# One core, three stages touched: attention frees score banks singly and runs new orders, the window layers divide probabilities in place, the last stage gets prefetched loads

**Trace summary.** One profiled execution on the slowest core, in us unless ns is written; L12 is line 12 of the kernel. 1 busy time (PEld: TensorE's weight loads), 2 busy tenths in 40 slices (PEclk: granted clock), 3 DMA queues, 4 the chain that ended last, 5 costly groups with the idle time before them and its releaser, 6 DMA issues. The chain is left out here.

```text
span 4645.2 us, 91631 instructions
## 1 busy us (share of the span) xinstructions
PE 4369.1 (94%) x31896; PEld 2946.2 (63%) x31896; DVE 3573.4 (77%) x7559; ACT 2972.8 (64%) x6873; POOL 1393.7 (30%) x1940
## 2 busy tenths in 40 slices
PE   8699999999999999599999999999999999999977
PEld 7534444443444443388888788877888887877857
DVE  7588888888888886477777777777777777777836
ACT  2157777777777778366666666665666666666632
POOL 3112222222222122333343433333333433333300
PEclk9779999999999999799999999999999999999988
DMA  8823344333333330200000000010100000000008
GB/s 297 262 42 58 66 93 82 62 63 54 62 69 66 73 71 16 79 15 24 19 24 19 24 19 24 19 46 20 67 24 19 24 19 24 19 24 15 19 14 289
DMA packets 196608, 270.02 MB, mean 58 GB/s; under 512 B 79056, under 2 KB 130128, under 8 KB 195408
## 3 DMA queue, kind: packets, MB, share of 16 engines
q1 hardware_dynamic: 196176, 264.40, 22.1%
HBM read 158.38 MB, written 105.38 MB: 57 GB/s over the span
## 5 line engine op out<-in xcount | busy, mean ns | idle before, releaser
L727 ACT ACTIVATE a_pt<-a_ring 128x512 f32<-128x512 f32 (+3 forms) x2560 | 1172.4, 544 | 372.3 <-PE a_ring L851 355.7
L778 DVE TENSOR_REDUCE a_mx<-a_ring 128x2 f32<-128x1024 f32 (+3 forms) x1096 | 1134.1, 1064 | 214.3 <-PE a_ring L865 115.5
L851 PE MATMUL a_ring<-a_qs,a_ks 49*128 49x512 f32 (+3 forms) x2560 | 562.9, 445 | 69.6 <-DVE a_mx L778 31.3
L1144 POOL TENSOR_TENSOR l_rn<-l_ssm,l_half 128x8 f32<-128x8 f32 x256 | 419.2, 1638 | 650.6 <-DVE l_ssm L1397 650.6
L889 PE MATMUL a_ot<-a_pt,a_vt 128*32 128x512 f32 (+3 forms) x5120 | 608.8, 555 | 2.0 <-ACT a_os L733 1.5
L865 PE MATMUL a_ring<-a_ks,a_qs 48*128 48x512 f32 (+3 forms) x2560 | 554.8, 427 | 54.4 <-DMA a_ks<-qk_d 34.9
L1243 ACT ACTIVATE l_pr<-l_pr,l_negm 128x256 f32<-128x256 f32 (+1 forms) x1024 | 503.2, 497 | 116.3 <-DVE l_negm L1449 115.8
L851 PEld LDWEIGHTS a_ring<-a_qs,a_ks 49*128 49x128 f32 x2560 | 249.8, 187 | 441.1 <-ACT a_pt L727 252.0
L666 POOL TENSOR_TENSOR a_gate<-a_gate 128x1 f32<-128x1 f32 x512 | 98.9, 193 | 1251.5 <-ACT a_pt L727 1237.6
L865 PEld LDWEIGHTS a_ring<-a_ks,a_qs 48*128 48x128 f32 x2560 | 258.3, 193 | 330.0 <-ACT a_pt L727 140.6
L1151 POOL TENSOR_TENSOR l_work<-l_work,l_rot 128x512 f32<-128x512 f32 x256 | 340.1, 1334 | 392.7 <-DVE l_work L1405 392.7
(11 more groups left out here) (167 smaller groups left out, 9089.1 us busy)
## 6 DMA issues: line engine op xcount, KB each, us to landing
qk_d<-p_parts SPq DMA_DIRECT2D x16, 2048.0 KB, 9.9
a_qs<-qk_d SPq DMA_DIRECT2D x192, 128.0 KB, 6.9
a_ks<-qk_d SPq DMA_DIRECT2D x192, 128.0 KB, 9.3
l_rot<-rot_s SPq DMA_DIRECT2D x32, 512.0 KB, 3.9
x_d<-l_dx SPq DMA_DIRECT2D x32, 512.0 KB, 2.7
l_xt<-x_d SPq DMA_DIRECT2D x24, 513.0 KB, 4.9
p_x_in<-x SPq DMA_DIRECT2D x16, 512.0 KB, 8.4
x_d<-p_xt SPq DMA_DIRECT2D x16, 512.0 KB, 4.7
```

The lines of the kernel that those rows point to most:

```text
L727: act.activation(pt[:, (g * STEPS + s) % NPT, 2 * piece + f, q0:CHUNK], bank("step", g, k, f)[:, q0:CHUNK], ACT.Exp).then_inc(exp_done.sem, 1)
L778: r = dve.tensor_reduce(mx[:, pr, :, t, kc], ring[:, banks[0]:banks[1] + 1, 0:w], AX.X, ALU.max)
L851: pe.matmul(bank("step", g, k, f)[:, q0:CHUNK], ks[rows, g % NSLOT, piece, kt * P:(kt + 1) * P], qs[rows, g % NSLOT, piece, c * CHUNK + q0 ...
L1144: pool.tensor_tensor(out=rn[:, a * HEADS:(a + 1) * HEADS], in0=ssm[:, a * HEADS:(a + 1) * HEADS], in1=half[:, 0:HEADS], op=ALU.pow).then_i ...
```

**Starting point.**

| What | Value |
|---|---|
| device time, median of 3 | 4646.29 us |
| the profiled execution's own time, and its span | 4647.18 us, 4645.2 us |
| TensorE matmuls busy | 4369.1 us (94%) |
| VectorE busy | 3573.4 us (77%) |
| ScalarE busy | 2972.8 us (64%) |
| GpSimd busy | 1393.7 us (30%) |
| first transfer issue of `attend`, first load of q there | 185.38 us, 196.65 us |
| first matmul of `attend` | 210.65 us |
| first transfer issue of `combine`, its first transposes on the chain | 4522.60 us, 4532.94 us |
| bytes read from and written to HBM | 158.38 MB, 105.38 MB |

**Task.**

```python
xn = layernorm(x)                              # x: 4 x 2048 x 256, f32
# attention: 16 heads of 16, causal, softmax
p = softmax(where(causal, -inf, q @ k.T * scale)); s = (p @ v) @ Wo.T + bo
# two layers (DEPTH = 2) on xn, 8 heads of 64, blocks of 128 that look one block back
def _layer(x, ...):
    h = shift_token(x); q, k, v = split(h @ wqkv)
    q, k = rotary_xpos(l2norm(q) * qs, l2norm(k) * ksc)
    sim = where(mask, -max, einsum('bhwid,bhwjd->bhwij', bq * 8, bk))
    o = einsum('bhwij,bhwjd->bhwid', softmax(sim), bv)
    x = x + o @ wo
    h = layernorm(shift_token(x)) * lg + lb
    a, g = split(h @ w1 + b1)
    return x + (a * gelu(g)) @ w2 + b2
out = x + s * silu(_layer(_layer(xn)))
```

**Modification.** In `attend`, a full pair of banks (512 columns each) is reduced by two instructions, each of which gives its bank back, where one reduced both; narrower pairs are still reduced at once. The orders of all engines are new there. The first constants and the rows of ones are loaded by ScalarE's queue, no longer by SyncE's ahead of q and k.

In `layers`, the divisors are taken for each unit (two heads), and ScalarE multiplies the probabilities by them in place (`scale_p`) before they are turned. `widen_d`, `turn_d`, `keep_d` and `divide` are gone; `high_o` and `low_o` read the sums in PSUM. The orders of all engines are new here too.

In `combine`, six buffers of inputs are loaded four chunks ahead, the first chunk and the weights are loaded from inside `layers`, tokens are dealt so that a partition's four rows lie side by side in HBM, the sums have two places in PSUM, the loop is written out, and GpSimd makes the last addition.

```diff
-            do("step", 0); do("unit", 48); do("weigh", -4); do("step", 1); do("unit", 49); do("weigh", -3)
...
+            do("weigh", -2); do("weigh", -1); do("unit", 51); do("unit", 52); do("row_out", 2); do("step", 3)
...
-                        until["mm"] = max(until.get("mm", 0), mm_used.at(at, m + 1))
+                        until["mm"] = max(until.get("mm", 0), mm_used.at(at, 2 * m + e + 1))
...
         def _(sp):
-            sp.dma_start(ident[:, :], ident_d).then_inc(consts, 16)
-            for e in range(2):
-                for f in range(2):
-                    rows, src = slice(f * HALF, (f + 1) * HALF), slice((f ^ e) * HALF, ((f ^ e) + 1) * HALF)
-                    sp.dma_start(stage[rows, e, 0], ident_d[src]).then_inc(consts, 16)
-                    sp.dma_start(stage[rows, e, 1], mask_d[src]).then_inc(consts, 16)
...
-            sp.wait_ge(ones_set, 1)
-            for f in range(2):
-                row = f * HALF + SROWS
-                for u in range(NSLOT):
-                    for r in range(NPAIR):
-                        sp.dma_start(ks[row:row + 1, u, r].bitcast(F32), ones[:, :]).then_inc(ones_in, 16)
...
+            act.dma_start(ident[:, :], ident_d).then_inc(consts, 16)
+            for e in range(2):
+                for f in range(2):
+                    rows, src = slice(f * HALF, (f + 1) * HALF), slice((f ^ e) * HALF, ((f ^ e) + 1) * HALF)
+                    act.dma_start(stage[rows, e, 0], ident_d[src]).then_inc(consts, 16)
+                    act.dma_start(stage[rows, e, 1], mask_d[src]).then_inc(consts, 16)
+            act.wait_ge(ones_set, 1)
+            for f in range(2):
+                row = f * HALF + SROWS
+                for u in range(NSLOT):
+                    for r in range(NPAIR):
+                        act.dma_start(ks[row:row + 1, u, r].bitcast(F32), ones[:, :]).then_inc(ones_in, 16)
...
-                    r = dve.tensor_reduce(mx[:, pr, :, t, kc], ring[:, banks[0]:banks[1] + 1, 0:w], AX.X, ALU.max)
+                if w < CHUNK and banks[1] == banks[0] + 1:
+                    dve.tensor_reduce(mx[:, pr, :, t, kc], ring[:, banks[0]:banks[1] + 1, 0:w], AX.X, ALU.max)\
+                       .then_inc(mm_used.sem, 2)
                 else:
                     for f in range(2):
-                        r = dve.tensor_reduce(mx[:, pr, f:f + 1, t, kc], ring[:, banks[f], 0:w], AX.X, ALU.max)
-                r.then_inc(mm_used.sem, 1)
+                        dve.tensor_reduce(mx[:, pr, f:f + 1, t, kc], ring[:, banks[f], 0:w], AX.X, ALU.max)\
+                           .then_inc(mm_used.sem, 1)
...
+            def combined(B, l, b, c, more):
+                if more or c < CPB - 1:
+                    return
+                wait(sp, "x1_ready", B, (CPB - 1) * KT)
+                sp.wait_ge(x_stored.sem, x_stored.at(B, 16 * (CPB - 2)))
+                for dst, src, t in first_loads:
+                    sp.dma_start(dst, src).then_inc(t, 16)
+
...
-            def keep_d(B, l, b, T, more):
-                wait(act, "od_ready", B, T)
-                wait(act, "rd_done", B, T + 1)
-                act.activation(rows_den[:, :], ptp, ACT.Copy).then_inc(S["rd_ready"].sem, 1)
+            def scale_p(B, l, b, i, more):
+                n = len(key_tiles(i // PAIRS)[0]) * P
+                wait(act, "rden_ready", B, i + 1)
+                p_ = probabilities(i)[1]
+                for h in range(2):
+                    e = act.activation(p_[:, h, 0:n], p_[:, h, 0:n], ACT.Copy, scale=rden[:, i % 3, h:h + 1])
...
-                wait(act, "od_ready", B, T + 1)
-                act.activation(o_hi[:, :, t * P:(t + 1) * P], o_div[:, :].rearrange("p (a n) -> p a n", n=P),
+                wait(act, "pv_done", B, (T + 1) * PAIRS)
+                act.activation(o_hi[:, :, t * P:(t + 1) * P], otp.rearrange("p (a n) -> p a n", n=P),
                                ACT.Copy).then_inc(S["oh_ready"].sem, 1)
...
-            def divisors(B, l, b, T, more):
-                wait(dve, "wide_ready", B, T)
-                wait(dve, "exp_done", B, (T + 1) * PAIRS)
-                dve.reciprocal(rden[:, :], den[:, T % 2]).then_inc(S["rden_ready"].sem, 1)
-
-            def divide(B, l, b, T, more):
-                wait(dve, "ol_ready", B, T)
-                wait(dve, "rd_ready", B, T + 1)
-                wait(dve, "pv_done", B, (T + 1) * PAIRS)
-                dve.tensor_tensor(out=o_div[:, :], in0=otp, in1=rows_den[:, :], op=ALU.mult)\
-                   .then_inc(S["od_ready"].sem, 1)
+            def divisors(B, l, b, i, more):
+                T, p = divmod(i, PAIRS)
+                wait(dve, "np_ready", B, i - 2)
+                wait(dve, "exp_done", B, i + 1)
+                dve.reciprocal(rden[:, i % 3], den[:, T % 2, 2 * p:2 * p + 2]).then_inc(S["rden_ready"].sem, 1)
...
                 dve.tensor_tensor(out=o_lo[:, :, t * P:(t + 1) * P],
-                                  in0=o_div[:, :].rearrange("p (a n) -> p a n", n=P),
+                                  in0=otp.rearrange("p (a n) -> p a n", n=P),
                                   in1=o_hi[:, :, t * P:(t + 1) * P].bitcast(F32), op=ALU.subtract)\
                    .then_inc(S["ol_ready"].sem, 1)
...
-            def turn_d(B, l, b, T, more):
-                wait(pe, "pts_ready", B, (T + 1) * PAIRS)
-                wait(pe, "wide_ready", B, T + 1)
-                for p in range(PAIRS):
-                    mm = pe.transpose(ptp[:, p * P:(p + 1) * P], wide_den[:, p * P:(p + 1) * P], ident[:, :])
-                mm.then_inc(S["rd_done"].sem, 1)
-
...
+def token_rows(a):
+
+    return a.rearrange("(c p t) d -> p c t d", p=P, t=TPC)
...
+        NS = 6
+        AHEAD = 4
...
+            def load(n):
+                s = n % NS
+                if n >= NS:
+                    sp.wait_ge(turned, n - NS + 1)
+                if n:
+                    sp.dma_start(o_in[s], o_v[:, n]).then_inc(loaded[s], 16)
+                    sp.dma_start(x2[s], x2_v[:, n]).then_inc(loaded[s], 16)
+                if n >= NS:
+                    sp.wait_ge(y_ready, n - NS + 1)
+                sp.dma_start(x_in[s], x_v[:, n]).then_inc(x_loaded[s], 16)
+
+            def store(n):
+                sp.wait_ge(y_ready, n + 1)
+                sp.dma_start(out_v[:, n], y[:, n % 4]).then_inc(stored[n % 4], 16)
+
+            for n in range(AHEAD):
+                load(n)
+            for n in range(NCHUNK):
+                if n + AHEAD < NCHUNK:
+                    load(n + AHEAD)
+                store(n)
...
+        @block.gpsimd
+        def _(pool):
+            for n in range(NCHUNK):
+                pool.wait_ge(y2_ready, n + 1)
+                pool.wait_ge(x_loaded[n % NS], 16 * (n // NS + 1))
+                pool.tensor_tensor(out=y[:, n % 4], in0=y[:, n % 4], in1=x_in[n % NS], op=ALU.add)\
+                    .then_inc(y_ready, 1)
...
+                for t in range(TPC):
+                    for k in range(KT):
+                        mm = pe.transpose(x2p[:, t, k * P:(k + 1) * P], x2[s][:, k, t:CHUNK:TPC], ident)
...
+        first_loads = [(lasting["w_raw"][:, :, :], i["wo"].rearrange("(k p) n -> p k n", p=P), came["consts"]),
+                       (lasting["bo"][:, :], i["bo"].partition_broadcast(P), came["consts"]),
+                       (first_o(lasting), token_rows(o_d)[:, 0], came["first"]),
+                       (first_x2(lasting), x_d[DEPTH].rearrange("k p (c n) -> p c k n", n=CHUNK)[:, 0], came["first"])]
+        layers(nc, x_d, split_d, kept, lasting, i["window"], i["ident"], first_loads)
+        combine(nc, i["x"], x_d[DEPTH], o_d, lasting, came, out)
```

More of the change, by code:

```diff
@@ L491, in tensor_order @@
[L491 to L495, removed]
+            do("step", 0); do("unit", 49); do("weigh", -3); do("step", 1); do("unit", 50); do("step", 2)
@@ L703, in around @@
             def around(do):
-                for n in range(0, 49):
+                for n in range(0, 35):
+                    do("step", n)
+                do("widen", 1)
+                for n in range(35, 49):
                     do("step", n)
                 do("split", 0)
[L707 to L710, removed]
+                for n in range(49, 80):
                     do("step", n)
@@ new lines, in around @@
+                do("square", 8 * c + 7)
+                do("exps", 16 * c + 3)
+                do("scale_p", 16 * c + 2)
+                do("scale_p", 16 * c + 3)
+                do("high_k", 4 * c + 2)
+                do("exps", 16 * c + 4)
+                do("keep_p", 16 * c + 2)
+                do("exps", 16 * c + 5)
+                do("squares", c - 1)
+                do("keep_p", 16 * c + 3)
+                do("scale_p", 16 * c + 4)
+                do("load", c + 1)
+                do("exps", 16 * c + 6)
@@ L1621, in around @@
-                do("rotated", 8 * c + 25)
-                do("low_u", 6 * c + 8)
-                do("rotate", 8 * c + 26)
+                do("rotate", 8 * c - 2)
```

(133 more changed lines are left out.)

764 lines of the change are left out of this document (317 added, 447 removed).

**Forecast.** The prediction took TensorE to bound the kernel where most of the change acts. From 4646 us it subtracted 60 (layers), 25 (last stage), 11 (start of attention) and 10 (attention), giving 4540 us, range 4505 to 4580.

**Outcome.** Run time went down by 2.6%.

The changed kernel takes 4525.82 us (median of 4 runs, 4523.61 to 4527.43), against 4646.33 us for the kernel before in the same session: a ratio of 0.9739, with a 95% interval of 0.9722 to 0.9756, or 120.5 us less. The profiled execution has a span of 4523.2 us.

A forecast was written before the change was run, and what follows sets the result against it.

The forecast's parts named there:

- four terms: Whole kernel: gains of 60 us in the layers, 25 in the last stage, 11 at the start of attention, 10 in attention.
- the banks let go one by one: Attention: first bank free 0.5 us sooner, against TensorE waits of some 30 us for such banks; 10 us gained.
- the earlier loads: Start of attention: 17 other issues leave the queue ahead of the first load of q; 11 us gained.
- VectorE's price: Attention: each full pair costs VectorE 146 ns more, some 105 us over 705 pairs, taking it to about 92%.
- 60 us forecast: Layers: four divisor transposes go, 0.60 us for each of 128 tiles, 77 us of span, counted as 60 us gained.
- forecast at 83%: Layers: the multiplications raise ScalarE from 65% to about 83%, still below TensorE.
- the 18.9 us of the forecast: Layers: time taken for one tile, about 18.9 us, against which ScalarE's added 4.1 us a tile was set.
- lose about as much as they gain: Layers: GpSimd's and VectorE's work was to stay about the same; no time was given for it.
- 25 us forecast: Last stage: 122 us would shrink through longer rows in HBM, loads four chunks ahead and early loads; 25 us gained.
- The other side: Layers and attention: ScalarE makes TensorE wait over 0.8 us a tile, VectorE slows attention 4%; about 4700 us; slower: chance 0.04.

**Why the prediction was right, and where its terms were off.**

The forecast was 4540 us with a range of 4505 to 4580 us; measured were 4525.82 us. Direction and size were right, but of the four terms only the last stage's was sized well, and the two largest errors went opposite ways. That they nearly cancelled was luck.

- **The main cause of the measured gain lies in attention, and its term was mis-sized.** The prediction had taken 10 us for the banks let go one by one and 11 us for the earlier loads. With the new attention stage alone the kernel takes 4587.68 against 4645.35 us, 57.7 us less, about half of the 120.5 us. The failed step was to price the release by TensorE's recorded waits for such banks, some 30 us, and to give the new orders no term at all. Those waits are only the ones of the old order. Letting banks go singly in the old orders gives just 9.4 us. The new orders with the pairs held whole make the stage 132.3 us longer (1821.6 against 1689.3 us in the traces), and with both it lasts 1623.7 us. The release buys an order that TensorE could not otherwise follow: it issued 6962 matmuls in 850 us where it had issued 6710. In all traces with the new attention, TensorE's idle time in the stage is 33 to 37 us below that with the old one. The rest is busy time of the same 12696 matmuls, which is 5 to 31 us less and differs between traces of the same code; what the granted clock has in it is open.
- **VectorE's price was read rightly and did not count.** I expected 146 ns more for a full pair and VectorE at about 92%; measured were 144 ns and 90.5% (769.28 of 850 us). It was paid out of VectorE's idle time: 161.7 us ahead of such reductions before, 79.0 us after.
- **The earlier loads were over-sized.** The load of q is issued 9.6 us sooner, but the first matmul starts 4.2 us sooner, since it also waits for the rows of ones, which now end last. With the issues put back the first matmul came 5.7 us later than in the changed kernel, and the whole kernel took 4531.73 us, a difference of 6 us that is not resolved. The failed step: a queue was emptied, and the next input of the same matmul was not asked after.
- **Layers: 60 us forecast, 38.5 us measured with the new layers alone.** Two sub-steps failed. The transposes were priced from their cadence in the trace, 0.60 us for four, at 60 us for all 512; leaving out 381 of them in the kernel before gave 22.7 us, 60 ns each, so all of them are worth about 30 us. TensorE's busy time did fall by 38.3 us there, but its idle time rose by 14.3 us. And ScalarE, forecast at 83% and measured at 79% (864.77 of 1100 us), was held to be free below TensorE's 99%. It was not: with the multiplications cut to 8 columns the kernel took 4494.55 us, 31.3 us less. Whether its load or the longer way from the divisors to the transposes costs these 31 us is open. (A tile takes 20.7 us by the stage borders, 2647.9 / 128, and not the 18.9 us of the forecast, which placed the start of the layers too late.) Without ScalarE's width the new layers would thus give about 70 us (38.5 + 31.3); what beyond the transposes' 30 us makes that up (the divisors' copies, the division, the new orders) was not separated.
- **GpSimd and VectorE "lose about as much as they gain"** held only roughly: both lost more, VectorE's 851.41 us of 1100 became 816.50, GpSimd's 409.58 became 379.26. And TensorE's busy share near 99% hid that VectorE's fixed order is nearly as tight: one head's multiplication on VectorE, at 0.40 us a unit, cost 25 us, and both cost 101 us. On GpSimd, busy 36% of the layers before, one head's multiplication gave 4513.4 us, and the layers were 25.1 us shorter in the trace than those of the changed kernel (18 us shorter than the shortest of five such traces).
- **Last stage: 25 us forecast, 26.3 us between the borders, 30.7 us with the new last stage alone.** The rate in its last 85 and 83 us rose from 301 to 340 GB/s. With the rows of 1 KB put back the stage lasted 6.0 us longer, so the longer rows are about a quarter of the gain; the early loads, the buffers and the rest were not tried one by one.
- **The other side**, at about 4700 us, needed ScalarE and VectorE to stall TensorE in each tile and in attention. No run shows that. A time of that size came another way: with its pairs of banks held whole the changed kernel took 4721.23 us, with VectorE less busy in attention (671.58 of 850 us) than in either kernel.

The forecast came out 14 us too high. With the parts measured alone, attention was put 37 us too low (57.7 against 21) and the last stage 6 us too low, the layers 21 us too high; the parts together fall 6 us short of their sum.

**What to carry to other kernels.**

Where every engine follows a fixed order and buffers are few, the recorded waits for a buffer are a poor bound on what freeing it sooner is worth: try the release together with a new order, since either alone may give little, or cost. An engine at 80% is not free beside one at 99% when both run fixed orders and hand work to each other; price an addition to it by leaving its width out in a run, and try extra work on the engine that waits longest, here GpSimd. When a queue is relieved, list everything that the first instruction waits for, and see what comes last then.

**What the runs showed of the hardware.**

- A reduction over two banks of 512 columns took 1222 ns, and over one 683 ns. The Trainium skill, page "VectorE: DVE Perf Modes", section on the TRN2 errata, gives an f32 `tensor_tensor` add (N + 151) / 0.96 ns; as an estimate for N = 1024 and 512 that is 1224 and 691 ns. The trace agrees for this reduction too, though it is another operation: cutting one in two costs the fixed part once more, 144 ns.
- VectorE's multiplication of up to 128x256 f32 in SBUF by a column, in place, ranged from 272 to 1458 ns, with medians of 350 and 354 ns over all forms, and means of 382 and 401 ns of the 128x256 form over 2300 to 4250 us, in the two kernels that had it. The Trainium skill, same page, perf-mode tier table, lets an f32 `tensor_scalar` in SBUF run at twice the rate of one element a cycle; estimated from that and the fixed part of the section above, (128 + 151) / 0.96 = 291 ns. The trace mostly lies above it. What stretches it no run here shows.
- 128x128 transposes on TensorE are recorded with some 280 ns each and follow one another in four to 0.60 us, yet leaving out 381 of them gained only 60 ns each.
- At the start of attention the granted clock stood at 0.50 (1.2 GHz) until about 280 us before and until about 264 us after, and then at 1.00 (2.4 GHz). Between 230 and 260 us, ahead of either rise, TensorE was busy 7.5 to 8.2 of each 10 us before and 7.1 to 7.6 after; from 260 us on, with ScalarE's exponentials set in, 9.4 us and more in both. The earlier rise does not belong to the change: two other kernels with the same new attention had 0.50 until 280 us too, and their stage lasted 1633.7 and 1641.3 us, where the changed kernel's lasted 1623.7 us.
- The same attention code, with the same 12696 matmuls, kept TensorE busy 1535.4 us at a mean granted clock of 0.96 in one trace and 1555.9 us at 0.95 in another, with idle times of 88.3 and 88.2 us.
